# Products that nothing reads in TensorE's waits, in the last block row of a Householder reduction

**Trace summary.** How to read it: one execution, slowest core, us unless ns; L and a number is a source line. 1 busy time by engine, 2 the same in 40 slices (tenths; PEclk the granted TensorE clock), 3 DMA queues, 4 the chain that set the end, 5 groups by cost and what they waited for, 6 DMA issues and landing times. The chain is left out here.

```text
span 4495.9 us, 79373 instructions
## 1 busy us (share of the span) xinstructions
PE 3305.7 (74%) x22490; PEld 2446.8 (54%) x22490; DVE 3518.8 (78%) x23483; ACT 1763.4 (39%) x6954; POOL 102.3 (2%) x185
## 2 busy tenths in 40 slices
PE   5787787777776666766665877877778007999998
PEld 5676776666666666666664544543435003555554
DVE  7898898898898888877778888888899993333332
ACT  2333343333333333344443545655565001444443
POOL 0000000000000000000000000000010000010010
PEclk6555555555555555555555988998889558999999
DMA  3000000000000000000000000000000000000000
GB/s 98 2 2 2 2 2 2 2 2 2 1 2 1 1 1 1 1 1 1 1 1 1 1 1 1 1 1 1 1 1 1 1 0 19 5 5 5 10 5 10
DMA packets 15184, 22.27 MB, mean 5 GB/s; under 512 B 621, under 2 KB 10394, under 8 KB 14234
## 3 DMA queue, kind: packets, MB, share of 16 engines
q1 hardware_dynamic: 14746, 17.20, 1.2%
HBM read 10.90 MB, written 6.29 MB: 4 GB/s over the span
## 5 line engine op out<-in xcount | busy, mean ns | idle before, releaser
L1161 PEld LDWEIGHTS hh_yps<-hh_XR,g_ag 128*128 128x128 bf16 x11469 | 546.7, 119 | 2.0 <-DVE g_ag L1051 2.0
L1192 PE MATMUL hh_redc<-hh_rc,g_ones 128*128 128x2 f32 x1020 | 296.3, 360 | 331.9 <-ACT hh_rc L1113 307.6
L1113 ACT ACTIVATE hh_rc<-hh_z,g_ident 128x1 f32<-128x1 f32 x510 | 151.3, 297 | 826.2 <-DVE hh_z L872 808.0
L1192 PEld LDWEIGHTS hh_redc<-hh_rc,g_ones 128*128 128x128 f32 x1020 | 255.3, 311 | 397.3 <-ACT hh_rc L1113 397.3
L1161 PE MATMUL hh_yps<-hh_XR,g_ag 128*128 128x3 bf16 x11469 | 438.2, 167 | 1.9 <-DVE g_ag L1051 1.9
L1194 PE MATMUL hh_upd<-hh_ry,g_ones 128*128 128x1 f32 x1020 | 299.1, 362 | 175.0 <-DVE hh_ry L891 167.7
L1194 PEld LDWEIGHTS hh_upd<-hh_ry,g_ones 128*128 128x128 f32 x1020 | 255.5, 311 | 218.8 <-DVE hh_ry L891 215.9
L1157 PE MATMUL hh_redb<-hh_red,g_ones 128*128 128x2 f32 x1022 | 285.2, 349 | 82.7 <-ACT hh_sqa L1099 76.5
L616 PE MATMUL p_gate<-p_hs,g_wihT 128*128 128x256 f32 (+2 forms) x624 | 319.7, 620 | 16.2 <-DVE p_hh L473 9.1
L1157 PEld LDWEIGHTS hh_redb<-hh_red,g_ones 128*128 128x128 f32 x1022 | 256.2, 311 | 123.7 <-issue 53.4
L1616 DVE TENSOR_TENSOR g_YT<-ew_C,ew_PR 128x56 f32<-128x56 f32 x1280 | 276.9, 216 | 41.8 <-issue 0.2
(11 more groups left out here) (471 smaller groups left out, 8359.4 us busy)
## 6 DMA issues: line engine op xcount, KB each, us to landing
out_dram<-p_ob SPq DMA_DIRECT2D x16, 256.0 KB, 2.3
g_V<-in_adj_dram SPq DMA_DIRECT2D x1, 1024.0 KB, 5.1
lstm_weights<-g_wihT SPq DMA_DIRECT2D x1, 1024.0 KB, 3.9
lstm_weights<-g_whhT SPq DMA_DIRECT2D x1, 1024.0 KB, 6.0
g_wihT<-lstm_weights SPq DMA_DIRECT2D x1, 1024.0 KB, 4.8
g_whhT<-lstm_weights SPq DMA_DIRECT2D x1, 1024.0 KB, 6.9
g_w<-in_L_gnn_W_dram SPq DMA_DIRECT2D x1, 512.0 KB
su_w<-in_L_gnn_W_dram SPq DMA_DIRECT2D x2, 128.0 KB
```

Of the source, the lines that this page charges most:

```text
L1113: a.activation(rc[:, 1:2], z[:, kb:kb+1], ACT.Copy, scale=ident[:, r%P:r%P+1]).then_inc(S['rcz'], 1)
L1161: mm = t.matmul(yps[:, 3*mb:3*mb+3], Ab[:, k, nb, mb*P:(mb+1)*P], XH[:, nb, 1::2], start=(nb==kb and k==0), stop=(nb==3 and k==2))
L1192: t.matmul(redc[:, 2*j:2*j+2], ones[:], rc[:], start=True, stop=True).then_inc(S['redc'], 1)
```

**Timings so far.**

| what | before |
|---|---|
| median of 3 runs | 4494.8 us (4493.66 to 4498.72) |
| the profiled execution | 4497.6 us, span 4495.9 us |
| TensorE products, busy | 3305.7 us, 74% |
| TensorE weight loads, busy | 2446.8 us, 54% |
| VectorE, busy | 3518.8 us, 78% |
| ScalarE, busy | 1763.4 us, 39% |

**Task.**

```python
deg = jnp.sum(A, axis=0) + jnp.sum(A, axis=1) - jnp.diagonal(A)
d_inv_sqrt = jnp.where(deg > 0, jax.lax.rsqrt(deg), 0.0)
L = jnp.diag(deg) - A
L_norm = d_inv_sqrt[:, None] * L * d_inv_sqrt[None, :]
_, U = jnp.linalg.eigh(L_norm)
agg = jnp.einsum('mn,bnd->bmd', U.T, features)
h = jax.nn.relu(agg @ W1 + b1)
out = h @ W2 + b2
return jnp.einsum('nm,bmd->bnd', U, out)
```

**Modification.** In the last block row TensorE gets products whose results nothing reads, at three places of each step: before the wait for the `redc` product, before the wait for the `yu` product, and after the `yu` product. In panels 12 and 13 they are bf16 products of 512 columns (three, one and one); in panels 14 and 15 fp32 products of 256 columns (one, one and none). They write to PSUM banks 1 and 3 of `upd`, which the steps don't use, and wait for no semaphore.

```diff
+                def filler(i, counts, bank):
+                    if i in (12, 13):
+                        for k in range(counts[0]):
+                            t.matmul(upd[:, 2*((bank+k)%2)+1, :], Ab[:, 0, 0, 0:P], Ab[:, 1, 0, :], start=True, stop=True)
+                    elif i>13:
+                        for k in range(counts[1]):
+                            t.matmul(upd[:, 2*((bank+k)%2)+1, 0:256], A[:, 0, 0:P], A[:, 0, 0:256], start=True, stop=True)
                 def step(r, i, j):
...
                     if j:
                         row(r, kb, j)
+                    filler(i, (3, 1), 0)
                     t.wait_ge(S['rcz'], r)
                     t.wait_ge(S['rc'], r)
                     t.matmul(redc[:, 2*j:2*j+2], ones[:], rc[:], start=True, stop=True).then_inc(S['redc'], 1)
+                    filler(i, (1, 1), 1)
                     t.wait_ge(S['ry'], r)
                     t.matmul(upd[:, 2, 0:1], ones[:], ry[:], start=True, stop=True).then_inc(S['yu'], 1)
+                    filler(i, (1, 0), 0)
```

**Effect.** The kernel now needs 0.62% more time.

The kernel became slower by 0.6%: 4522.92 us (median of 3 runs, 4522.56 to 4525.59) against 4494.8 us; ratio 1.0062, 95% interval 1.0044 to 1.008.

A forecast was written before the change was run, and what follows sets the result against it. The last block row was taken as a chain through VectorE and ScalarE passing half-clocked TensorE three times a step; 127 x 0.27 = 34 us, less under a tenth for panel ends and climb, gave 4462 us, range 4440 to 4560.

The forecast's parts named there:

- lift the clock to full: Last block row: streaming fillers raise TensorE's clock from 0.50; held likelier than not, with faster given 0.60.
- a gain of 0.27 us a step: Last block row, 127 steps: estimated saving at full clock from products on the path, 34 us in all.
- whether the clock stays up: Last block row: left open, since the same columns take half as long once the clock has risen.
- two products in series: Yu and norm products before VectorE's norm wait: 0.11 us less each at the faster clock, 0.22 us at least.
- The other side: Last block row: streaming too thin, clock stays 0.50, fillers overrun their waits, 4584 us; slower given 0.30.
- price of 0.9 us and 0.5 us a step: Estimated loss if the clock stays 0.50: 0.9 us in 64 steps, about 0.5 us in 63.

**Why the prediction was wrong.**

- **The main cause.** TensorE's clock never rose. In the last block row (panels 12 to 15, 127 steps) the kernel with the change shows a granted clock of 0.50 in every window, even where TensorE is busy 50.00 us of 50. Its fillers, the products that nothing reads (five bf16 products a step, or two fp32 ones), therefore ran at 1.2 GHz and held up real products: three of them took 1.48 us in a wait of 0.74 us. A step took 4.12 us in panels 12 and 13 and 4.01 us in panels 14 and 15, against 3.87 us, 24.3 us from the first step to the last. That the number was at fault is shown by changing it: with nine bf16 products a step the clock was 1.00 but for the panels' starts, the steps took 3.66 to 3.68 us in the median, and the kernel 4474.95 us against 4499.25 us; with five fp32 products a step in the last two panels the clock was 1.00 there as well, from the third step on.

- **The step that failed.** The prediction expected the fillers to lift the clock to full, and with it a gain of 0.27 us a step. It held this likelier than not, "since the fillers would stream nearly half of each step at 1.2 GHz". No row bore that out: the rows showed only that this stretch, with short products, had half clock and that another stage, with long ones, had 0.97, and nothing in between. The place of the change between these two was a guess. The runs put it between five and nine bf16 products a step, and between two and five fp32 ones; where in between is not shown. What the prediction called open, whether the clock stays up, has the same answer: with 20 products back to back ahead of the same fillers the clock rose to 0.96 for 5 us and was back at 0.50 in the next 5 us.

- **Near in size, in part by luck: what the clock is worth.** The prediction put 0.27 us a step on the full clock, at least 0.11 us for each of two products in series, the yu product and the norm product (the sum over the partitions that starts a step's chain through ScalarE). With the clock at 1.00 the step was 0.19 us shorter in the median. The norm product alone gave that: 0.39 us from its start to ScalarE's reading, against 0.59 us. The yu product ahead of it gave nothing: from ScalarE's read of the squares to the norm product's start it is 0.33 us, against 0.34 us, so it was the squares that this product had waited for. One product was worth nearly twice what it was put at, the other nothing. From the first step to the last, nine fillers gained 21.7 us (501.0 less 479.3): about 0.2 us in most steps and 0.8 to 0.9 us at each of three panel ends (7.5 to 7.6 us instead of 8.4), less what the first one or two steps of each panel cost while the clock climbed (4.5 to 5.1 us each).

- **The other side, foreseen but too dear.** The way to a slower kernel was named rightly: clock at half, fillers longer than their waits. Its price of 0.9 us and 0.5 us a step was 0.25 us and 0.14 us. The prediction charged the overrun of the fillers nearly in full. But the weights of the real product load under the filler ahead of it: redc started 0.32 us late behind three fillers (0.57 us after `rc` was read, not 0.25 us) and then took 0.43 us instead of 0.58 us, so that VectorE was late by 0.15 us. The filler behind yu put off the norm product's start by 0.23 us (0.57 us after the squares were read, not 0.34 us), and from that start ScalarE waited 0.46 us instead of 0.59 us, so that it was late by 0.10 us. With the fillers before redc alone a step of panels 12 and 13 cost 0.15 us more and one of panels 14 and 15 nothing; with those beside yu alone 0.10 and 0.14 us. These add up to the loss. That the time lies within 4440 to 4560 us is luck: this way was reckoned at 4584 us, outside that range, and the other at 4462 us.

- **What the Trainium skill says of the clock.** The Trainium skill, "TensorE: Matmul & The Clock Gate", section "What's actually happening", says that half clock is the default and that recent activity of TensorE releases it. The runs agree in direction (0.50 with five bf16 fillers, 1.00 with nine). They add that "busy" in the profile is no measure of that activity: a stretch of 50.00 us busy in 50 stood at 0.50, one of 105.61 in 110 at 1.00.

**What to carry to other kernels.**

In this kernel too few fillers only cost, or were free at best: they ran at the slow clock and held up the real work. With enough of them each took half the time and the real products sped up too. Dose them upward until the granted clock of the stretch changes, and read that row before the time; here the better dose was larger, against intuition. What a filler costs is read from its place, by the slack of the product behind it: the fp32 product ahead of redc cost nothing, the same one ahead of yu 0.14 us a step.

**What the runs showed of the hardware that was not expected.**

- TensorE can be busy by the profile's records for 50.00 us of 50 at a granted clock of 0.50, while a stretch that is a little less busy (105.61 us of 110) has 1.00.
- The rise and the fall are both quick: up within the first two steps of a panel with nine bf16 or five fp32 fillers a step, and down within about 5 us once only five followed a burst. With nine bf16 fillers the clock fell at each panel's end; with five fp32 ones it stayed at 1.00 over the end of panel 14, though TensorE had the same wait of 1.65 us there and was busy 2.71 us of 5. Why it fell with the one kind and not with the other is not shown.
- A product behind a filler can be quicker from its start: at the same 0.50 the norm's two products took 0.42 us behind a filler instead of 0.56 us, and ScalarE read their result 0.46 us after their start instead of 0.59 us. Their weights began to load 0.27 us ahead of them (2041.21 to 2041.48), under the filler, instead of 0.04 us (2382.66 to 2382.70).
